# A weight load moves from SyncE's queue to ScalarE's, between two square roots

## The chip, the cores and the metric

One Trainium2 chip, 8 NeuronCores, one launch. Every core runs the same program on 256 of the 2048 rows and holds its own copy of all weights in device memory; the cores exchange nothing. The metric is the device time in microseconds of the slowest core. Each core has TensorE (PE), VectorE (DVE), ScalarE (ACT), GpSimd (POOL) and SyncE (SP). DMA transfers are issued by an engine's sequencer and carried out by the core's 16 DMA engines.

## The reference, cut to what matters

```python
xn = _layernorm(x, axis=-1)
# s: a Taylor-like block plus a float FFN (F = 1248)
approx_up = xn @ up_w.T
delta = xn @ gate_w.T - local_point
approx_out = approx_up @ local_approx_output.T + sum_over_6_orders(...)
s = approx_out + (silu(xn @ ffn_gate_w.T) * (xn @ ffn_up_w.T)) @ ffn_down_w.T
# g: silu of an FFN with ternary integer weights and scales (F = 1792)
g = _silu(_L0_ffn_ref(xn, gate_t, up_t, down_t, gate_s, up_s, down_s))
x = x + s * g
```

x is 2048 x 512 in float32. The weights of the two FFNs are read once by each core.

## The kernel before, in words

Both FFNs are cut into tiles of 128 hidden units: 14 integer tiles ("A") and 10 float tiles ("B"). The 24 tiles are called units and run in the written order `ORDER = "BBBABAABAABAABABAABAAAAB"`, so units 0, 1 and 2 are the first three float tiles. A unit's weights are a chunk of 1536 columns of `raw`: 512 for gate, 512 for up, 512 for down. `raw` has six such buffers.

**Float units.** ScalarE copies each third of a chunk into a rounded `whi` (L288), VectorE subtracts to get the remainder `wlo` (L377). Gate and up are three passes of four matmuls each on TensorE: whi by xhi, whi by xlo, wlo by xhi (L513). Unit u's down products run after the gate and up of unit u + 2 (L603). The rows x are split in the same way into `xhi` and `xlo`.

**The start.** SyncE issues, without a wait, the two halves of x (`xrow`, L208), the local projection's weights (`lraw`, L210: two loads for the distance, one for the projection), gate and up of unit 0 (L213), the small vector table `vecs` (L219), gate and up of unit 1 and of unit 2 (L213), the down thirds of units 0 to 2 (L216) around the whole chunk of unit 3 (L224), and from then on whole chunks (L236) and fuse weights (L239), the later ones behind waits for a free buffer. The first three units' gate-and-up loads each have a semaphore of their own, `s_part[u][0]`; a load adds 16 to it.

VectorE takes the statistics of the two row tiles (L353, L357). ScalarE takes the square root of tile 0's variance (L298), the negated mean (L300), and the square root of tile 1's (L298 again). It then loads the table for silu (L301), copies two quarters of the turned x (L304), rounds the projection weights once they have landed (L307), rounds gate and up of unit 0, makes the 16-bit form of x (L312), and rounds gate and up of unit 1. VectorE's own order is similar: x's parts, the projection's remainder (L369), the remainders of unit 0, `delta` and `up` (L396, L398), the remainders of unit 1. The second square root is what VectorE's reciprocal (L361) and the normalised rows of tile 1 (L364) wait for, and through them the transposes (L629).

TensorE multiplies 23 idle tiles, transposes x, computes distance and projection from the local weights (L518, L513), then the gate and up of unit 0, then of unit 1, and so on. Gate and up of unit 1 wait for both halves of the split weights of that unit.

Every queue runs its work in the order in which it is written. No scheduler is involved.

Of the kernel before, what the change touches and what calls it, by code (L numbers as in the profile page):

```python
# [25 lines left out]
CW = KT * P  # L26
CHUNK = 3 * CW
# [37 lines left out]
def build(nc, x, wA, wB, wlocal, wfuse, vec, dscale, out):  # L65
    with ExitStack() as ctx:
        def sb(name, shape, dt):
            return ctx.enter_context(nc.sbuf_tensor(name, shape, dt))
# [4 lines left out]
        def sem(name):  # L73
            return ctx.enter_context(nc.semaphore(name))
# [17 lines left out]
        raw = sb("raw", [P, RAW, CHUNK], F32)  # L92
# [42 lines left out]
        s_part = [[sem(f"s_part{u}_{p}") for p in range(2)] for u in range(SPLIT)]  # L135
# [48 lines left out]
        def banks(u):  # L184

            return pair[(u + 1) % 2]

        def landed(u, part):
            if u < SPLIT:
                return s_part[u][part // 2], 16  # L190
            return s_raw[u % RAW], 16 * (u // RAW + (u % RAW >= SPLIT))

        def both(n):

            return slice(2 * n, 2 * n + 2)

        @block.sync
        def _(sp):
            def source(u):
                n = NTH[u]  # L200
                return (wA if ORDER[u] == "A" else wB)[:, n * CHUNK:(n + 1) * CHUNK]

            def target(u):
                to = raw[:, u % RAW, :]
                return to.bitcast(I32) if ORDER[u] == "A" else to

            for i in range(RT):
                sp.dma_start(xrow[:, i, :], x[i * P:(i + 1) * P, :]).then_inc(s_x[i], 16)  # L208
            for n, part in enumerate(LOCAL_PARTS):
                sp.dma_start(lraw[:, part], wlocal[:, part]).then_inc(s_local[n], 16)  # L210
            def gate_and_up(u):
                part = slice(0, 2 * CW)
                sp.dma_start(target(u)[:, part], source(u)[:, part]).then_inc(s_part[u][0], 16)  # L213

            def last(u):
                sp.dma_start(target(u)[:, DOWN], source(u)[:, DOWN]).then_inc(s_part[u][1], 16)  # L216

            gate_and_up(0)
            sp.dma_start(vecs[:, :], vec).then_inc(s_vec, 16)  # L219
            gate_and_up(1)  # L220
            gate_and_up(2)
            last(0)

            sp.dma_start(target(SPLIT), source(SPLIT)).then_inc(s_raw[SPLIT % RAW], 16)  # L224
            last(1)
            last(2)
            for u in range(SPLIT + 1, UNITS):
                before = u - RAW
                if before >= 0:
                    if ORDER[before] == "A":  # L230
                        sp.wait_ge(s_int, NTH[before] + 1)
                        sp.wait_ge(s_wdown, NTH[before] + 1)
                    else:
                        for p in range(3):
                            sp.wait_ge(s_wlo[p], NTH[before] + 1)
                sp.dma_start(target(u), source(u)).then_inc(s_raw[u % RAW], 16)  # L236
                if u in FUSE_AFTER:
                    m = FUSE_AFTER[u]
                    sp.dma_start(fraw[:, m, :], wfuse[:, m * H:(m + 1) * H]).then_inc(s_fuse[m], 16)  # L239
            sp.dma_start(dsb[:, :], dscale).then_inc(s_ds, 16)  # L240

            for n, (i, cols) in enumerate(RESULTS):
                sp.wait_ge(s_res, n + 1)
                sp.dma_start(out[i * P:(i + 1) * P, cols], res[:, i, cols]).then_inc(s_out[n], 16)
            for n in range(len(RESULTS)):
                sp.wait_ge(s_out[n], 16)
# [27 lines left out]
        @block.scalar  # L274
        def _(act):
            def integers_down(u):
                a = NTH[u]
                act.wait_ge(*landed(u, 2))
                if a >= WD:
                    act.wait_ge(s_down, UNIT_A[a - WD] + 1)  # L280
                act.activation(wdown[:, a % WD, :], raw[:, u % RAW, DOWN].bitcast(I32), ACT.Copy).then_inc(s_wdown, 1)  # L281

            def weights_high(u, p):
                b = NTH[u]
                act.wait_ge(*landed(u, p))
                if b >= WB and p == 0:
                    act.wait_ge(s_down, UNIT_B[b - WB] + 1)
                act.activation(whi[:, b % WB, PARTS[p]], raw[:, u % RAW, PARTS[p]], ACT.Copy).then_inc(s_whi[p], 1)  # L288

            def fuse_high(m):  # L290
                act.wait_ge(s_fuse[m], 16)
                act.activation(fhi[:, m, :], fraw[:, m, :], ACT.Copy).then_inc(s_fhi, 1)

            act.wait_ge(s_eps, 1)
            act.activation(unused[:, 0:1], eps[:, :], ACT.Sqrt)
            for i in range(RT):
                act.wait_ge(s_ag, i + 1)
                act.activation(rstd[:, i:i + 1], mv[:, i, 1:2], ACT.Sqrt, bias=eps[:, 0:1]).then_inc(s_sd, 1)  # L298
                if i == 0:
                    act.activation(negm[:, :], mv[:, 0, 0:1], ACT.Copy, scale=-1.0).then_inc(s_neg, 1)  # L300
            act.activation(unused[:, 1:2], eps[:, :], ACT.Silu)  # L301
            for k in (1, 3):
                act.wait_ge(s_T, k + 1)
                act.activation(xhi[:, k, :], turned[:, k, 0:ROWS], ACT.Copy).then_inc(s_xhi_act, 1)  # L304
            act.wait_ge(s_local[2], 16)
            for part in PROJECTION_HALVES:
                act.activation(lhi[:, part], lraw[:, part], ACT.Copy).then_inc(s_phi, 1)  # L307
            weights_high(0, 0)
            weights_high(0, 1)
            for n in range(2):  # L310
                act.wait_ge(s_xlo, n + 1)
                act.activation(xhi16[:, both(n), :], turned[:, both(n), 0:ROWS], ACT.Copy, scale=XS).then_inc(s_xhi16, 1)  # L312
            weights_high(1, 0)
            weights_high(1, 1)
            for u in range(UNITS):
                coming = ORDER[u + 2] if u + 2 < UNITS else None
                if u == UNIT_A[0]:
                    act.wait_ge(s_scales, 2)
                act.wait_ge(s_gate, u + 2)
                act.activation(sg[:, u % 2, :], banks(u)[0][:, 0:ROWS], ACT.Silu,  # L320
                               scale=vecs[:, GSC + NTH[u]:GSC + NTH[u] + 1] if ORDER[u] == "A" else 1.0).then_inc(s_silu, 1)
                if coming == "B":
                    weights_high(u + 2, 0)
                act.wait_ge(s_free, u + 2)
                if u >= HB:
                    act.wait_ge(s_down, u - HB + 1)
                act.activation(hhi[:, u % HB, :], h32[:, u % 2, :], ACT.Copy).then_inc(s_hhi, 1)  # L327
                if coming == "A":
                    integers_down(u + 2)
                if coming == "B":  # L330
                    weights_high(u + 2, 1)
                if u < SPLIT:
                    weights_high(u, 2)
                if coming == "B" and u + 2 >= SPLIT:
                    weights_high(u + 2, 2)
                if u in FUSE_AFTER:
                    fuse_high(FUSE_AFTER[u])
            for i in range(RT):
                act.wait_ge(s_ascaled, i + 1)
                act.activation(g[:, i, :], g[:, i, :], ACT.Silu).then_inc(s_g, 1)  # L340
# [347 lines left out]
```

## Time and profile before

| | us |
|---|---|
| median of 3 runs | 107.16 (106.11 to 107.22) |
| profiled execution, device time | 107.6 |
| its span on the slowest core (core 3) | 105.8 |
| spans of the eight cores | 103.7 to 105.8 |
| TensorE busy on core 3 | 99.8 (94%) |
| VectorE, ScalarE, GpSimd busy | 71.8, 53.0, 6.2 |

The page shows one core, the slowest. Busy shares are over the span. A row of the timeline gives the start of a group of like instructions, their time, the engine, the line, what is written and read, and in brackets the idle time before it with what ended it. A "q" behind an engine's name is its sequencer: an SPq row at a DMA is the issuing of the transfer, not the transfer. Half of the work of understanding this kernel is to see when each load of the first 20 us is used.

### The profile page before, as it was taken

What the parts mean: (1) busy time and instruction counts of PE and PEld (TensorE: products, weight loads), DVE (VectorE), ACT (ScalarE), POOL (GpSimd) and SP (SyncE); (2) the same over time, 40 slices, a digit from 0 to 9 for tenths busy, and PEclk for the clock granted to TensorE, in tenths of its full rate; (3) what the DMA queues carried; (4) which work ended last, traced back from release to release, by engine and by line L of the source; (5) the groups of instructions that cost most, each with busy time, mean ns of one, the idle gap of its engine ahead of it and who ended that gap; (6) DMA issues with size and microseconds to landing.
All of it is one profiled execution on the core that took longest, in us unless ns stands there. A gap on an engine that the chain in (4) does not pass through costs nothing.

```text
span 105.8 us, 1914 instructions; the slowest of 8 cores (103.7 to 105.8 us)
## 1 busy us (share of the span) xinstructions
PE 99.8 (94%) x702; PEld 86.1 (81%) x702; DVE 71.8 (68%) x153; ACT 53.0 (50%) x114; POOL 6.2 (6%) x15
## 2 busy tenths in 40 slices
PE   6979979999999999999999999999999999999970
PEld 4738869988977898898889898889887889888970
DVE  0497569948987964995596975397677796603441
ACT  5183758249448617843765664556456734230000
POOL 2073450000000000000000000000000000000000
PEclk9999999999999999999999999999999999999999
DMA  2989999999999999999999999999100000000211
GB/s 62 256 136 267 289 297 339 311 321 297 297 303 307 282 321 351 314 283 317 339 331 336 292 330 319 332 304 353 77 0 0 6 0 0 3 0 0 99 50 50
DMA packets 6344, 22.67 MB, mean 214 GB/s; under 512 B 832, under 2 KB 1344, under 8 KB 6336
## 3 DMA queue, kind: packets, MB, share of 16 engines
q1 hardware_dynamic: 6336, 22.57, 68.4%
q8 instruction: 5, 0.08, 0.3%
q14 instruction: 3, 0.02, 0.1%
HBM read 22.04 MB, written 0.52 MB: 213 GB/s over the span
## 4 chain that ended last, share of the span: by engine, by line
PE 82%; DMA 9%; SPq 3%; DVE 1%; issue 1%; ACT 1%; DVEq 0%
PE gate L513 24%; PE turned L603 24%; PE up L513 23%; DMA raw<-in_wB 9%; PE turned L611 7%; PE gate L611 2%; SPq L210 1%; PE turned L615 1%; SPq L208 1%; DVE wlo L377 1%; ACT whi L288 1%; DVE late L489 0%; SPq L219 0%; SPq L213 0%; DVE xn L503 0%
## 5 line engine op out<-in xcount | busy, mean ns | idle before, releaser
L377 DVE TENSOR_TENSOR wlo<-raw,whi 128x512 fp32r<-128x512 f32 x30 | 19.7, 686 | 4.6 <-ACT whi L288 4.2
L327 ACT ACTIVATE hhi<-h 128x256 fp32r<-128x256 f32 x24 | 10.0, 418 | 24.5 <-DVE h L455 24.5
L288 ACT ACTIVATE whi<-raw 128x512 fp32r<-128x512 f32 x30 | 17.5, 618 | 4.0 <-DMA raw<-in_wB 4.0
L603 PE MATMUL turned<-wdown,hhi 128*128 128x512 f32 x28 | 11.7, 416 | 0.0
L455 DVE SCALAR_TENSOR_TENSOR h<-up,vecs,sg 128x256 f32<-128x256 f32 x14 | 6.7, 481 | 7.1 <-PE up L513 7.0
L603 PE MATMUL turned<-wdown,hlo 128*128 128x512 f32 x28 | 11.0, 393 | 0.0
L468 DVE TENSOR_TENSOR hlo<-h,hhi 128x256 fp32r<-128x256 f32 x24 | 10.0, 419 | 1.0 <-ACT hhi L327 1.0
L385 DVE TENSOR_SCALAR wint<-raw 128x1024 f16<-128x1024 int32 x14 | 9.5, 682 | 0.0
L281 ACT ACTIVATE wdown<-raw 128x512 fp32r<-128x512 int32 x14 | 8.6, 617 | 0.0
L513 PE MATMUL gate<-xhi,wint 128*128 128x256 f16 x56 | 8.6, 275 | 0.0
L513 PE MATMUL up<-xhi,wint 128*128 128x256 f16 x56 | 8.4, 273 | 0.0
L513 PE MATMUL up<-xlo,wint 128*128 128x256 f16 x56 | 8.4, 273 | 0.0
L513 PE MATMUL gate<-xlo,wint 128*128 128x256 f16 x56 | 8.4, 273 | 0.0
L320 ACT ACTIVATE sg<-gate,vecs 128x256 f32<-128x256 f32 x14 | 6.5, 464 | 2.7 <-PE gate L513 2.7
L513 PEld LDWEIGHTS gate<-xhi,wint 128*128 128x128 f16 x56 | 4.3, 98 | 4.1 <-DVE h L455 2.8
L513 PEld LDWEIGHTS gate<-xhi,whi 128*128 128x128 f32 x40 | 5.9, 188 | 2.1 <-issue 0.9
L603 PE MATMUL turned<-whi,hhi 128*128 128x512 f32 x18 | 7.6, 421 | 0.0
L513 PE MATMUL gate<-xhi,whi 128*128 128x256 f32 x40 | 6.6, 287 | 1.0 <-DVE wlo L377 0.7
L455 DVE SCALAR_TENSOR_TENSOR h<-up,sg 128x256 f32<-128x256 f32 x10 | 4.2, 423 | 4.7 <-PE up L513 4.6
L603 PE MATMUL turned<-wlo,hhi 128*128 128x512 f32 x18 | 7.1, 394 | 0.0
L603 PE MATMUL turned<-whi,hlo 128*128 128x512 f32 x18 | 7.0, 391 | 0.0
L513 PE MATMUL gate<-xlo,whi 128*128 128x256 f32 x40 | 6.3, 279 | 0.0
(109 smaller groups left out, 193.9 us busy)
## 6 DMA issues: line engine op xcount, KB each, us to landing
raw<-in_wA SPq DMA_DIRECT2D x14, 768.0 KB, 11.5
raw<-in_wB SPq DMA_DIRECT2D x7, 768.0 KB, 12.5
fraw<-in_wfuse SPq DMA_DIRECT2D x7, 256.0 KB, 13.0
raw<-in_wB SPq DMA_DIRECT2D x3, 512.0 KB, 10.0
raw<-in_wB SPq DMA_DIRECT2D x3, 256.0 KB, 12.1
xrow<-in_x SPq DMA_DIRECT2D x2, 256.0 KB, 3.5
lraw<-in_wlocal SPq DMA_DIRECT2D x2, 128.0 KB, 3.4
lraw<-in_wlocal SPq DMA_DIRECT2D x1, 256.0 KB, 6.6
```

What stands on the lines that cost most here:

```text
L208: sp.dma_start(xrow[:, i, :], x[i * P:(i + 1) * P, :]).then_inc(s_x[i], 16)
L281: act.activation(wdown[:, a % WD, :], raw[:, u % RAW, DOWN].bitcast(I32), ACT.Copy).then_inc(s_wdown, 1)
L288: act.activation(whi[:, b % WB, PARTS[p]], raw[:, u % RAW, PARTS[p]], ACT.Copy).then_inc(s_whi[p], 1)
L320: act.activation(sg[:, u % 2, :], banks(u)[0][:, 0:ROWS], ACT.Silu, scale=vecs[:, GSC + NTH[u]:GSC + NTH[u] + 1] if ORDER[u] == "A" else 1 ...
L327: act.activation(hhi[:, u % HB, :], h32[:, u % 2, :], ACT.Copy).then_inc(s_hhi, 1)
L377: dve.tensor_tensor(wlo[:, b % WB, part], raw[:, u % RAW, part], whi[:, b % WB, part].bitcast(F32), ALU.subtract).then_inc(s_wlo[p], 1)
L385: dve.tensor_scalar(wint[:, a % INTS, :], raw[:, u % RAW, 0:2 * CW].bitcast(I32), 1.0, None, ALU.mult)\
L455: dve.scalar_tensor_tensor(out=h32[:, u % 2, :], in0=banks(u)[1][:, 0:ROWS], scalar=vecs[:, USC + NTH[u]:USC + NTH[u] + 1] if ORDER[u] == ...
L468: dve.tensor_tensor(hlo[:, u % HB, :], h32[:, u % 2, :], hhi[:, u % HB, :].bitcast(F32), ALU.subtract)\
L513: ins = pe.matmul(bank[:, 0:ROWS], w[:, k * P:(k + 1) * P], rows[:, k, :], start=(first and k == 0), stop=(final and k == KT - 1))
L603: ins = pe.matmul(acc[i][:, :], h[:, u % HB, i * P:(i + 1) * P], w, start=(n == 0 and p == 0), stop=(last and p == len(passes) - 1))
L611: pe.matmul(bank, a[:, m, rows], w[:, m, cols], start=(start and m == 0 and p == 0), stop=False)
```

## The change

SyncE no longer issues gate and up of unit 1. ScalarE issues that load, with the same source, destination, size (512 KB) and semaphore, after the negated mean and ahead of the second square root. A DMA issued by ScalarE goes into ScalarE's own queue. Nothing is computed differently.

```diff
             gate_and_up(0)
             sp.dma_start(vecs[:, :], vec).then_inc(s_vec, 16)
-            gate_and_up(1)
             gate_and_up(2)
             last(0)
...
                 act.activation(rstd[:, i:i + 1], mv[:, i, 1:2], ACT.Sqrt, bias=eps[:, 0:1]).then_inc(s_sd, 1)
                 if i == 0:
                     act.activation(negm[:, :], mv[:, 0, 0:1], ACT.Copy, scale=-1.0).then_inc(s_neg, 1)
+
+                    act.dma_start(raw[:, 1, 0:2 * CW], wB[:, CHUNK:CHUNK + 2 * CW]).then_inc(s_part[1][0], 16)
```

SyncE's queue at the start of the program, before (gate-and-up loads are `raw<-in_wB 128x1024`, down thirds `128x512`):

```order
1 L208 DMA xrow<-in_x 128x512 x2
2 L210 DMA lraw<-in_wlocal 128x256 x2
3 L210 DMA lraw<-in_wlocal 128x512
4 L213 DMA raw<-in_wB 128x1024
5 L219 DMA vecs<-in_vec 128x35
6 L213 DMA raw<-in_wB 128x1024 x2
7 L216 DMA raw<-in_wB 128x512
8 L224 DMA raw<-in_wA 128x1536
```

The same place on SyncE with the change:

```order
4 L213 DMA raw<-in_wB 128x1024
5 L219 DMA vecs<-in_vec 128x35
6 L213 DMA raw<-in_wB 128x1024
7 L216 DMA raw<-in_wB 128x512
8 L223 DMA raw<-in_wA 128x1536
```

One of the three gate-and-up loads is gone; everything behind it moves up by one place.

ScalarE's first instructions with the change (line numbers of the changed kernel):

```order
3 L297 ACTIVATE rstd<-mv,eps 128x1
4 L299 ACTIVATE negm<-mv 128x1
5 L301 DMA raw<-in_wB 128x1024
6 L297 ACTIVATE rstd<-mv,eps 128x1
7 L302 ACT_TABLE_LOAD
8 L302 ACTIVATE unused<-eps 128x1
9 L305 ACTIVATE xhi<-turned 128x256 x2
10 L308 ACTIVATE lhi<-lraw 128x256 x2
```

Row 5 is new; the second square root (row 6) and all behind it on ScalarE now follow the issue of a DMA.

## Rows read from the trace of the kernel before

**Rows 1.** The page of the slowest core: busy times, and DMA share in 40 slices.

```profile
PE 99.8 (94%) x702; PEld 86.1 (81%) x702; DVE 71.8 (68%) x153; ACT 53.0 (50%) x114; POOL 6.2 (6%) x15
...
DMA  2989999999999999999999999999100000000211
```

**Rows 2.** Spans and granted clocks of single cores.

```profile
core 1: 105.3 us, clock 0.997
core 2: 104.7 us, clock 1.000
core 3: 105.8 us, clock 1.000
...
core 7: 103.7 us, clock 1.000
```

**Rows 3.** The chain that ended last, core 3: start, length, what.

```profile
3.98 10.04 DMA raw<-in_wB
...
14.05 0.64 ACT whi L288
...
14.81 0.70 DVE wlo L377
...
15.65 1.64 PE gate L513 x12
```

**Rows 4.** SyncE's sequencer on core 3: start, time, issues.

```profile
3.98 0.93 SPq L213 DMA_DIRECT2D raw<-in_wB  x2
4.95 2.09 SPq L216 DMA_DIRECT2D raw<-in_wB  x1
```

**Rows 5.** The page's DMA issues: count, KB each, median us from issue to landing.

```profile
xrow<-in_x SPq DMA_DIRECT2D x2, 256.0 KB, 3.5
```

**Rows 6.** Timeline of core 3, all engines, single rows.

```profile
5.01 0.29 ACT L298 ACTIVATE rstd<-mv,eps 128x1 f32<-128x1 f32 x1 [2.79 <-DVE mv L357]
5.21 0.19 ACT L300 ACTIVATE negm<-mv 128x1 f32<-128x1 f32 x1
...
5.90 0.29 ACT L298 ACTIVATE rstd<-mv,eps 128x1 f32<-128x1 f32 x1 [0.49 <-DVE mv L357]
...
7.83 0.92 PE L518 MATMUL gate<-xhi,lhi 128*128 128x256 f32 x4
...
9.14 0.73 ACT L307 ACTIVATE lhi<-lraw 128x256 fp32r<-128x256 f32 x2 [0.89 <-DMA lraw<-in_wlocal]
...
11.14 1.15 ACT L288 ACTIVATE whi<-raw 128x512 fp32r<-128x512 f32 x2 [1.27 <-DMA raw<-in_wB]
...
11.83 0.74 PE L513 MATMUL gate<-xhi,whi 128*128 128x256 f32 x4 [0.23 <-ACT whi L288]
11.93 0.64 POOL L268 TENSOR_SCALAR minus<-vecs 128x6 f32<-128x6 f32 x1 [3.03 <-DMA vecs<-in_vec]
12.20 1.06 ACT L312 ACTIVATE xhi<-turned 128x512 f16<-128x512 f32 x2
...
18.67 0.71 PE L513 MATMUL gate<-xhi,whi 128*128 128x256 f32 x4
```

**Rows 7.** Stretches of core 3: busy us by engine, clock, DMA share, GB/s.

```profile
5.40:7.90 2.50, 1.81 (x12) 0.97 (x10) 2.39 (x9) 1.98 (x6) 2.00 (x4) 1.00 0.85 137
10.50:13.00 2.50, 2.27 (x20) 2.06 (x19) 1.29 (x3) 1.86 (x4) 0.99 (x2) 1.00 0.95 283
...
18.67:80.00 61.33, 61.33 (x450) 53.29 (x450) 46.52 (x98) 35.07 (x76) 0.00 (x0) 1.00 0.90 289
```

**Rows 8.** TensorE on core 7, timeline: local work, start of units 0 and 1.

```profile
7.83 0.93 PE L518 MATMUL gate<-xhi,lhi 128*128 128x256 f32 x4
...
10.97 0.63 PE L513 MATMUL gate<-xhi,whi 128*128 128x256 f32 x4
...
13.77 0.63 PE L513 MATMUL gate<-xhi,whi 128*128 128x256 f32 x4
```

**Rows 9.** TensorE on core 2, timeline: the start of unit 2.

```profile
17.64 0.63 PE L513 MATMUL gate<-xhi,whi 128*128 128x256 f32 x4
```

**Rows 10.** TensorE on core 1, timeline: the start of unit 1.

```profile
15.08 0.71 PE L513 MATMUL gate<-xhi,whi 128*128 128x256 f32 x4 [0.21 <-DVE wlo L377]
```

## The prediction

> **What bounds the kernel now.** I read the page first: TensorE is busy for 99.8 of 105.8 us and the DMA share is at 9 tenths from the second slice to the 28th [rows 1]. So two resources are full, and the question is which one a moved load touches. The stretches answer it: from 18.67 us, where TensorE starts unit 2, to 80 us it is busy 61.33 of 61.33 us at a granted clock of 1.00, with DMA at 0.90 and 289 GB/s [rows 7]. Nothing waits for a load there. From unit 2 on the end is fixed by TensorE: 105.8 - 18.67 = 87.1 us on core 3, and 104.7 - 17.64 = 87.1 us on core 2 [rows 2, 6, 9]. Hence my measure for the change is the moment at which TensorE starts unit 2, on the slowest core.
>
> Next the chain that ended last: it hangs on the load of unit 1's gate and up, issued at 3.98 us and landed 10.04 us later, then 0.64 us on ScalarE, 0.70 us on VectorE, and TensorE at 15.65 us [rows 3]. The timeline shows what is ahead of it: the projection's weights land at 9.14, unit 0's gate and up at 11.14, `vecs` at 11.93; TensorE starts unit 0 at 11.83, the first time that it waits for ScalarE's whi [rows 6]. The loads land in the order of issue. An unhindered unit 0 takes TensorE 13.77 - 10.97 = 2.80 us [rows 8], so on core 3 unit 1 could have started at 11.83 + 2.80 = 14.63 and started 1.02 us later, for the load that the change moves.
>
> **Removed from SyncE.** One issue of about 0.47 us, half of the 0.93 us of two [rows 4]. It was followed by an issue that took 2.09 us [rows 4], so this sequencer runs ahead of the data; DMA is busy 0.85 to 0.95 of the time [rows 7], and the issues behind move up by 0.47 us without their data coming sooner on a full path. I cost this at nothing; the cover is the backlog, and if it went, each issue would be 0.47 us early, a gain.
>
> **Added to ScalarE.** The negated mean ends at 5.21 + 0.19 = 5.40 us, the second square root starts at 5.90 after a wait for VectorE [rows 6]. No row shows ScalarE issuing a DMA; the nearest are SyncE's, 0.47 us and 2.09 us [rows 4]. With 0.47 the issue fits into the idle 0.50 us. With 2.09 the square root starts at about 7.5, 1.6 us late, and with it the reciprocal, the rows of tile 1, the transposes and TensorE's local work (7.83 us, becoming 9.4 us). On core 7 that work takes 10.97 - 7.83 = 3.14 us up to unit 0 [rows 8], so unit 0 could start at 12.6 us. I take 0.47, the ordinary issue. It turns out not to matter for the sum: below, unit 0 starts at 13.8 us anyway, and that later load is the cover for either value.
>
> **Moved: the place of the load among the others.** This is the term that counts. At 5.40 us SyncE's queue still holds the projection's weights, unit 0's load, `vecs`, unit 2's load and more. In its own queue unit 1's load is behind none of them. A load needs at most 3.5 us from issue to landing for 256 KB [rows 5], of which 0.262 MB at 283 GB/s [rows 7] are 0.9 us; so about 2.5 us at most are start-up, and its data flow from 7.9 us at the latest. On core 3 unit 0's load had then 11.14 - 7.9 = 3.2 us to go. If both queues are served in turn, each gets half the DMA path until unit 1's 512 KB are through, and all these bytes go ahead of unit 0's last ones. What do 512 KB cost? 0.524 MB at 283 GB/s are 1.85 us; from `vecs` at 11.93 to unit 1's landing at 14.05 it is 2.1 us [rows 3, 6]. I take 2.0 us. As 2.0 is less than 3.2, unit 0's load is late by the whole of it: 11.14 + 2.0 = 13.1 us. The projection's load is late also, by up to 2.0 us (11.1 us instead of 9.14), and its TensorE work then ends about 2.5 us later (9.14 to 11.6), at 13.6 us: just under unit 0's start.
>
> The Trainium skill, DMA: Bandwidth & Descriptors, section Queues, rings and completion order, says that a DMA engine takes the queues that have work in turn and drains a whole packet of one before it switches. It calls 9 to 17 descriptors typical for a packet. If a packet held an engine's whole part of a load, then by that rule an engine already in unit 0's part would finish it first; on an engine still at the projection, unit 1's part would go ahead of unit 0's, and the sum would stay.
>
> **The sum, core 3.** Unit 0 starts at 13.1 + 0.69 (11.14 to 11.83) = 13.8, against 11.83 [rows 6]. Unit 1 is now limited by the later of two: TensorE is free at 13.8 + 2.8 = 16.6; and ScalarE, whose order is unit 0's whi (1.15 us), 16-bit x (1.06 us), unit 1's whi [rows 6], reaches unit 1's whi at 13.1 + 2.15 = 15.25, after which 15.65 - 14.05 = 1.6 us pass to TensorE's start [rows 3], so 16.85. Unit 1 starts at 16.8, 1.15 us later than 15.65, although its own load has landed long before. Unit 2 follows in 2.8 to 3.0 us (18.67 - 15.65 = 3.02 before): 19.7 on 18.67, **+1.1 us**. The gain of 1.02 us at unit 1 and the loss of 2.0 us at unit 0 are both in it. The other cores gain less, as they waited less at unit 1 (core 1 started it at 15.08 [rows 10], core 7 not at all [rows 8]), so they move by 1 to 2 us and the field closes up.
>
> The profiled execution took 107.6 us, 1.8 over its span, and lies 0.4 above the median of 107.16. So 108.7 by its own time, and **108.3 us** on the median.
>
> **The rivals.**
>
> A, *shared path* (the forecast): +0.6 to +2.0 around +1.1, which is 107.8 to 109.2. For it: a backlog of some 6 us on one queue (issue at 3.98, landing at 14.03 [rows 3]). Chance 0.53.
>
> B, *no loss, no gain*: ScalarE's issue is held up behind SyncE's 2.09 us one, or its data come in turn behind unit 0's load. Then unit 0 is late by the square root only, at 12.6 us at the worst, unit 1 follows at 15.4 to 15.6, against 15.65: between -0.3 and +0.4, or 107.1. Against it: the data would have to start after about 9.1 us, 3.7 us after the negated mean. Chance 0.22.
>
> C, *faster*: two queues move more than one in this stretch. 5.40 to 7.90 us has only 137 GB/s at a DMA share of 0.85 [rows 7], so these engines are occupied, not productive. If unit 1's load filled that hole, unit 0 would stay at 11.83, unit 1 start at 14.63 (14.9 by ScalarE's order) and unit 2 at 17.4 to 17.7 on core 3, beside 17.64 on core 2 [rows 9]: 1.0 us under 18.67, or 106.1. It decides if unit 0's load is late by less than about 0.9 us. Chance 0.18.
>
> The Trainium skill, in the same page under Issuing engines are not separate DMA queues, speaks against C: transfers from all issuing engines run on the same 16 DMA engines and interleave, and a second issuer saves only sequencer time. By that the hole would not be filled.
>
> D, *slower still*: mixing two streams lowers the rate. At 137 GB/s [rows 7] unit 1's 0.524 MB cost 3.8 us instead of 2.0, unit 2 starts at 21.5, and the time is 107.16 + 2.9 = 110.1. The later loads would then also be late. Chance 0.07.
>
> **How the numbers follow.** A difference of 1%, 1.07 us, is what this kernel's runs can tell from none (they span 1.1 us). Of A, 0.40 lie over 108.23 and 0.13 below; with D that makes slower 0.47. B gives 0.20 to the same and 0.02 to faster, C 0.05 and 0.13: same 0.38, faster 0.15. The range 106.1 to 109.4 takes in A, B and the upper half of C, and leaves out D and about 0.1 of C. A alone is 107.8 to 109.2.
>
> **What would show it.** Under A, unit 0's whi on the slowest core waits for its DMA to about 13 us, the wait of unit 1's whi for a DMA is gone, and the chain hangs on unit 0's or the projection's load instead of unit 1's. ScalarE's DMA row lasts about 0.5 us and the second square root stays within 0.5 us of 5.90. Unit 2 starts at 19 to 20 us and is 87.1 us from the end. A landing of unit 0's load near 11 us refutes the shared path; a stretch of 5.4 to 7.9 us with well over 137 GB/s would be C's sign. The forecast is also wrong if TensorE, now idle for up to 2 us ahead of unit 0, came back at a lower granted clock; no row shows that, as all its rows here stand at 1.00 [rows 7].

## The result and the profile after

The changed kernel takes 111.86 us (median of 5 runs, four of them 111.05 to 112.64) against 106.49 us of the kernel before in the same comparison: a ratio of **1.047, 95% interval 1.042 to 1.052**. In some runs of most kernels here, the one before included, two or more cores stand at a mean clock near 0.83 and the time is above 118 us; all ratios leave these out. The change made the kernel slower by some 5 us, where I had forecast slower by 1.1 us. The time lies outside my range (106.1 to 109.4).

The page of the slowest core, core 6 in this execution (112.64 us, span 110.9 us): busy times, TensorE in 40 slices, its granted clock, the DMA share, and the queues.

```profile
PE 102.0 (92%) x702; PEld 88.7 (80%) x702; DVE 71.8 (65%) x153; ACT 53.1 (48%) x114; POOL 6.1 (6%) x15
...
PE   6989913999999999999999999999999999999980
...
PEclk9999995569999999999999999999999999999999
DMA  2999999956589999999999999995000000000211
...
q1 hardware_dynamic: 6192, 22.04, 62.0%
q10 hardware_dynamic: 144, 0.52, 1.5%
```

TensorE has a hole in slices 6 and 7 (13.9 to 19.4 us) and a granted clock near half in slices 7 to 9. q1 is SyncE's queue, q10 ScalarE's, with the one load. TensorE's busy time grew by 2.2 us over [rows 1] with the same 702 matmuls: these are slower matmuls, not more of them. The eight spans are 105.7 to 110.9 us, against 103.7 to 105.8 before.

The chain that ended last on core 6: start, length, what.

```profile
4.96 11.81 DMA raw<-in_wB
...
16.79 0.64 ACT whi L287
...
17.55 0.70 DVE wlo L378
...
18.39 2.90 PE gate L514 x12
```

It is the chain of [rows 3] again, hanging on the same load. That load now lands at 16.77 us instead of 14.02, and the first gate passes behind it take 2.90 us where they took 1.64.

The timeline of core 6, the rows that answer to [rows 4, 6].

```profile
4.95 0.29 ACT L297 ACTIVATE rstd<-mv,eps 128x1 f32<-128x1 f32 x1 [2.73 <-DVE mv L358]
4.96 0.40 ACTq L301 DMA_DIRECT2D raw<-in_wB  x1
...
6.13 0.29 ACT L297 ACTIVATE rstd<-mv,eps 128x1 f32<-128x1 f32 x1 [0.80 <-DVE mv L358]
...
10.17 1.16 ACT L287 ACTIVATE whi<-raw 128x512 fp32r<-128x512 f32 x2 [1.07 <-DMA raw<-in_wB]
...
11.22 0.63 PE L514 MATMUL gate<-xhi,whi 128*128 128x256 f32 x4
...
16.79 1.15 ACT L287 ACTIVATE whi<-raw 128x512 fp32r<-128x512 f32 x2 [4.50 <-DMA raw<-in_wB]
...
18.39 1.20 PE L514 MATMUL gate<-xhi,whi 128*128 128x256 f32 x4 [4.18 <-DVE wlo L378]
```

Unit 0's gate and up are not late (10.17 us; 11.14 on core 3 before). ScalarE issues the DMA in 0.40 us, beside its first square root, and the second one waits for VectorE as before. Unit 1's weights come 6.6 us behind unit 0's, and TensorE stands still for 4.18 us. On core 3 before it stood still for 0.73 us at this place, and ran unit 1 at full clock (timeline, stretch):

```profile
15.65 0.71 PE L513 MATMUL gate<-xhi,whi 128*128 128x256 f32 x4 [0.73 <-DVE wlo L377]
...
15.65:18.67 3.02, 3.02 (x25) 2.87 (x25) 2.99 (x8) 2.36 (x5) 0.00 (x0) 1.00 1.01 336
```

Stretches of core 6: the wait, unit 1, and the long rest; columns as in [rows 7].

```profile
16.80:18.00 1.20, 0.00 (x0) 0.00 (x0) 0.45 (x1) 1.20 (x3) 0.00 (x0) 0.65 1.01 350
18.40:23.60 5.20, 5.20 (x24) 5.20 (x25) 4.37 (x10) 2.17 (x5) 0.00 (x0) 0.50 0.85 295
23.65:80.00 56.35, 56.35 (x411) 49.31 (x411) 41.63 (x87) 32.40 (x70) 0.00 (x0) 1.00 0.86 285
```

The granted clock falls during the wait and stands at 0.50, the 1.2 GHz level, through all of unit 1; from unit 2 on it is 1.00 again. So the loss on core 6 against core 3 before adds up in two terms: unit 1 starts at 18.39 instead of 15.65 (**2.74 us**) and takes 23.65 - 18.39 = 5.26 us instead of 3.02 (**2.24 us**). Together 4.98, of 5.1 us of span. The rest, 110.9 - 23.65 = 87.2 us, is what it was. On core 7 the clock was at 0.50 at another place, from 7.7 to 11.1 us, behind a late second tile of x (5.85 us); that core's span is 105.7 us.

### The profile page after: what moved, and what is told of

Its sections match the earlier page's. It is cut to its first block, busy times and chain, and to the rows that moved or that the text cites. A ratio compares the mean times of both kernels' runs of the same rounds, so it can differ in the third digit from the quotient of the medians.

```text
span 110.9 us, 1914 instructions; the slowest of 8 cores (105.7 to 110.9 us)
## 1 busy us (share of the span) xinstructions
PE 102.0 (92%) x702; PEld 88.7 (80%) x702; DVE 71.8 (65%) x153; ACT 53.1 (48%) x114; POOL 6.1 (6%) x15
## 4 chain that ended last, share of the span: by engine, by line
PE 81%; DMA 14%; DVE 2%; ACT 1%; issue 0%; DVEq 0%
PE gate L514 24%; PE up L514 23%; PE turned L604 23%; DMA raw<-in_wB 11%; PE turned L612 7%; DMA xrow<-in_x 3%; PE gate L612 2%; PE turned L616 1%; DVE wlo L378 1%; DVE bn L354 1%; ACT whi L287 1%; DVE late L490 0%; DVE xn L504 0%; PE gate L616 0%; DVE mv L358 0%
## 5 line engine op out<-in xcount | busy, mean ns | idle before, releaser
L287 ACT ACTIVATE whi<-raw 128x512 fp32r<-128x512 f32 x30 | 17.5, 617 | 5.6 <-DMA raw<-in_wB 5.6
L514 PEld LDWEIGHTS gate<-xhi,whi 128*128 128x128 f32 x40 | 6.5, 210 | 5.0 <-issue 4.4
## 6 DMA issues: line engine op xcount, KB each, us to landing
raw<-in_wB SPq DMA_DIRECT2D x7, 768.0 KB, 11.1
raw<-in_wB SPq DMA_DIRECT2D x3, 256.0 KB, 12.2
raw<-in_wB ACTq DMA_DIRECT2D x1, 512.0 KB, 11.8
```

What stands on the lines that cost most here:

```text
L514: ins = pe.matmul(bank[:, 0:ROWS], w[:, k * P:(k + 1) * P], rows[:, k, :], start=(first and k == 0), stop=(final and k == KT - 1))
```

## Why does the load land late?

From the packets and the semaphore steps of all eight cores I took three times, as means over the cores: when the first packet of ScalarE's queue starts, and when the loads land.

| us, mean of 8 cores | first packet | unit 0 | unit 1 | unit 2 | unit 0 down |
|---|---|---|---|---|---|
| before | | 10.2 | 12.6 | 14.4 | 15.7 |
| changed | 9.0 | 9.6 | 14.6 | 13.1 | 15.0 |

The load issued at 4.3 to 5.0 us moves its first byte at 9.0, about when unit 0's load is through. Then it shares the path with unit 2's load and unit 0's down third and needs 5.5 us for 512 KB. The packets of core 6 by queue (packets, MB, share of the 16 engines), from 5 to 9.7 us and from 9.7 to 16.8 us:

```profile
q1 hardware_dynamic: 634, 1.14, 96.9%
...
q1 hardware_dynamic: 526, 1.64, 73.5%
q10 hardware_dynamic: 144, 0.52, 24.0%
```

In the first stretch there is no packet of ScalarE's queue at all; in the second it gets a quarter of the engines' time. Behind this stand two claims: (1) a load of the second queue waits behind loads that SyncE issued before it, though not behind all of them (unit 2's was issued earlier too, and lands beside it), and then shares the path with SyncE's loads; (2) the late landing and the clock behind the gap are the whole loss. The rivals were a second queue slow by itself, an order of no importance, and a clock that is a bystander. The experiments took them one by one.

## Experiments on the second queue

**ScalarE's issue moved to the front.**

```diff
             act.activation(unused[:, 0:1], eps[:, :], ACT.Sqrt)
+            act.dma_start(raw[:, 1, 0:2 * CW], wB[:, CHUNK:CHUNK + 2 * CW]).then_inc(s_part[1][0], 16)
```

(and not behind the negated mean). Expected: 

> The changed kernel with ScalarE's issue moved up to about 2.2 us, right behind its warm-up square root and ahead of the first real one. Theory 'equal shares once both queues are filled': its data start at about 4 us and land at 8 to 9 us, ahead of unit 0's; the distance and projection weights and unit 0's load are late by up to 2 us (unit 0's at 11.5 to 12 us), as I had forecast for the change itself; unit 2 starts about 1 us later than before: 107 to 108.5. Rival 'ScalarE's load always comes behind what SyncE has queued': it lands at 12 us or later, unit 0's load stays at 9.6 to 10.2 us, and the time is within 1 us of before or slower.

Measured: 1.036 (1.028 to 1.045). First packets at 2.8 us, landing at 7.3; x's second tile at 7.8 instead of 4.7, the projection's weights at 9.7 instead of 8.3, unit 0's load at 11.1 instead of 10.2. On core 3 (VectorE's statistics, TensorE's first real work):

```profile
7.58 0.69 DVE L354 BATCH_NORM_STATS2 bn<-xrow 128x6 f32<-128x512 f32 x1 [2.63 <-DMA xrow<-in_x]
...
8.93 1.09 PE L627 MATMUL turned<-ident,xn 128*128 128x128 f32 x4 [3.37 <-DVE xn L365]
```

ScalarE's queue is not slow: issued at 1.06 us, it is moving bytes 1.7 us later. Equal shares at once held: between its first packet and its landing SyncE's queue moved 0.49 MB beside its 0.52. I had missed the worst victim: the local weights were 1.4 us late and unit 0's load 0.9, but x's second tile 3 us. TensorE idled 3.37 us, and the transposes and local work behind it ran at half clock:

```profile
8.90:13.00 4.10, 4.07 (x19) 3.82 (x20) 3.67 (x9) 3.90 (x9) 3.94 (x8) 0.50 1.02 328
```

Hence 3.6% and not the 1% expected.

**SyncE holds its later loads back**, until unit 0's have landed, or only until the negated mean.

```diff
+            sp.wait_ge(s_part[0][0], 16)      # the long hold; the short one: sp.wait_ge(s_neg, 1)
             gate_and_up(2)
             last(0)
```

Long hold, expected: 

> The changed kernel, but SyncE waits until unit 0's gate and up have landed before it issues unit 2's and all behind it. Theory 'shared from unit 0 on': unit 1's load on ScalarE's queue is late because it shares the DMA engines with unit 2's and the following loads; alone it lands about 11.6 to 12.2 us, unit 1 starts without a wait at about 13.8 us; unit 2's load, issued at about 9.7, lands near 13.5 and costs little: 106 to 108. Its first packets tell what held them back before: with few loads of SyncE queued they start at 6 to 7.5 us if they were held behind SyncE's queued loads, and at 8.2 to 9.8 us as now if ScalarE's queue is slow to start or unit 0's load alone is in front. Rival 'ScalarE's queue is slow by itself': it lands at 14 or later again and the time is 111 or more.

Short hold, expected: 

> The changed kernel, but SyncE waits for ScalarE's negated mean (about 5.2 us) before it issues unit 2's gate and up and all behind it, so that ScalarE's issue of unit 1's load comes ahead of these and only behind unit 0's load and the vector table. Theory 'a load of the second queue comes behind the loads that were issued before it, and then shares': first packets at about 8.1 us, as with the long hold (now 9.2), landing at 12.5 to 13.3 us instead of 14.6 since half of the path goes to unit 2's load; no core falls to half clock behind unit 0; 106.8 to 108.5. Rival 'which loads of SyncE were issued first does not matter, only that they share': first packets at 9.2, landing at 14 to 14.6, 110 to 112.

Measured, long hold: 1.009 (1.004 to 1.015), first packets at 8.1, landing at 11.2. Short hold: 1.011 (1.005 to 1.017), first packets at 8.0, landing at 13.1. Core 0 of the long hold, packets by queue from 5 to 8.2 us and from 8.2 to 11.6 us:

```profile
q1 hardware_dynamic: 208, 0.55, 88.3%
...
q10 hardware_dynamic: 144, 0.52, 42.7%
q1 hardware_dynamic: 209, 0.23, 25.6%
```

Nothing else being queued behind, the load takes 3.1 us and not 5.5. So of the 3.4 us between the landings of the long hold and of the changed kernel the sharing is 2.4 us, and the later first packet the rest. The short hold gives the same first packet, but SyncE's queue moves about 1 MB beside it, twice its own 0.52, and the landing is back at 13.1. Core 0 of the short hold, packets by queue from 8 to 12.9 us:

```profile
q1 hardware_dynamic: 429, 0.99, 62.9%
q10 hardware_dynamic: 143, 0.52, 34.2%
```

With unit 2's load and unit 0's down third issued ahead of it (the change), the first packet comes 1 us later still. The rival of a queue slow by itself falls. That no core would fall to half clock in the short hold was a miss: in the profiled execution (108.93 us, not in the ratio) core 5 did, and was the slowest. Its timeline and stretch of unit 1:

```profile
15.60 0.71 PE L515 MATMUL gate<-xhi,whi 128*128 128x256 f32 x4 [1.78 <-DVE wlo L379]
...
15.60:19.91 4.31, 4.31 (x25) 4.31 (x25) 4.28 (x10) 2.06 (x5) 0.00 (x0) 0.63 1.01 339
```

The long hold is not free: the loads behind it land later (unit 3's at 18.9 us, against 17.6 in the changed kernel and 18.5 in the kernel before), and core 0 has TensorE busy for 71.89 of 72.96 us behind unit 2's start, where [rows 7] show no idle time.

**SyncE waits before unit 0's load.**

```diff
+            sp.wait_ge(s_neg, 1)
             gate_and_up(0)
```

Expected: 

> The changed kernel, but SyncE waits for the negated mean already before unit 0's gate and up, so that at ScalarE's issue (about 4.9 us) only x and the local weights are queued. Theory 'behind what was issued before': the first packets come at 5.5 to 6.8 us and not at 8.1 or 9.2; unit 1's load lands at 8.5 to 10 us and unit 0's at 11 to 12.5 us, so the time is 108 to 111. Rival 'the DMA engines are slow to take up ScalarE's queue once they are at work': first packets at 8 us or later whatever SyncE has queued.

Measured in one execution: 109.73 us. First packets at 6.3 us, unit 1's load at 11.8 (9.7 to 12.8 by core), unit 0's at 12.5. The first packet followed the emptier queue, which was the question; the landing was later than I had it, as the two loads shared from start to end. Unit 0 started at 12.5 to 13.7 us, behind waits of 1.46 to 2.57 us on TensorE, and on five of eight cores most of it ran at half clock.

| kernel | SyncE's loads issued earlier and still to land | first packet | unit 1 lands |
|---|---|---|---|
| front | x's first tile | 2.8 | 7.3 |
| wait before unit 0 | local weights | 6.3 | 11.8 |
| short hold | the same, unit 0, table | 8.0 | 13.1 |
| long hold | the same, unit 0, table | 8.1 | 11.2 |
| changed | the same, unit 2, unit 0 down | 9.0 | 14.6 |

The first packet moves with what was issued ahead, the time from there to the landing with what SyncE's queue moves beside it. But the load does not wait for all that was issued ahead. At its first packet SyncE's queue had moved 0.21 MB of 0.26 (front), 0.96 of 1.05 (wait before unit 0), 1.38 and 1.45 of 1.59 (short and long hold), and in the changed kernel 1.71 MB of 2.4 (2.1 on the two cores where ScalarE issued ahead of unit 0's down third), means of the cores: there most of unit 2's load was still to come. Why it overtook these bytes and not the others is open. Where in the path from sequencer to DMA engines the load waits, these runs can't say.

## Experiments on what the late landing costs

**One queue, unit 1's load behind unit 2's; and behind unit 0's down third too.**

```diff
-            gate_and_up(1)
             gate_and_up(2)
+            gate_and_up(1)      # the first kernel
             last(0)
+            gate_and_up(1)      # the second kernel, instead
```

The first, expected: 

> SyncE issues unit 2's gate and up before unit 1's; ScalarE issues nothing. Theory 'late landing': all that the change does is to land unit 1's load at about 14.6 us (mean of the cores) instead of 12.6; here it takes the place of unit 2's load in one queue, whose landing was 14.4 us before, so unit 1 starts about as late as in the changed kernel, on some cores the granted clock falls to half after the gap on TensorE, and the time is 110 to 112.5. Rival 'second queue': the loss comes from having two queues or from ScalarE issuing (slower transfers, late square root); then one queue with another order costs at most the 2 us of the late load with no more than that, 107 to 109.

The second, expected: 

> The kernel before with unit 1's gate and up moved behind unit 0's down third in SyncE's queue; ScalarE issues nothing. Its landing should be at 14.7 to 15.1 us (where unit 0's down third lands in the kernels so far), as late as in the changed kernel (14.6 to 14.8). Theory 'late landing and the clock behind it are all of the loss': 3 to 5% slower than before, with cores whose gap ahead of unit 1 is 2 us or more at half clock behind it. Rival 'the second queue costs something of its own': 1.5 to 2.5% slower and every core at full clock.

Measured, first: 1.012 (1.001 to 1.022), unit 1's load at 13.5 us, all cores at full clock. The load was not as late as assumed (14.4), so this decides nothing between the theories. It puts 0.9 us of lateness at about 1.2 us, with an interval of 0.1 to 2.3 us.

Second: **1.043 (1.038 to 1.048)**, landing at 15.0 us, seven of eight cores at half clock behind unit 0. ScalarE issues nothing here. Timeline of core 0, and its stretch of unit 1:

```profile
15.88 1.15 ACT L288 ACTIVATE whi<-raw 128x512 fp32r<-128x512 f32 x2 [3.90 <-DMA raw<-in_wB]
...
17.48 0.71 PE L513 MATMUL gate<-xhi,whi 128*128 128x256 f32 x4 [2.75 <-DVE wlo L377]
...
17.48:21.93 4.45, 4.45 (x25) 4.45 (x25) 4.37 (x10) 2.07 (x5) 0.00 (x0) 0.62 1.01 336
```

With a landing like the changed kernel's and one queue, the loss is the changed kernel's. The rival that the second queue costs something of its own falls, but for the 0.4 us by which this landing is later than 14.6.

**The gap alone.** TensorE waits ahead of unit 1 in the kernel before: for unit 0's down third, and in a second kernel for unit 3's load.

```diff
             for u in range(1, UNITS):
+                if u == 1:
+                    pe.wait_ge(s_part[0][1], 16)      # or: pe.wait_ge(s_raw[SPLIT % RAW], 16)
                 gate_up(u)
```

Short, expected: 

> The kernel before (one queue), but TensorE waits ahead of unit 1 until unit 0's down third has landed, which was at 15.7 us (14.1 to 17.0 by core): a gap on TensorE as the changed kernel has it, with no second queue and all loads in their places. Theory 'the gap alone takes the clock': unit 1 starts at 15 to 17 us, on at least one core in two runs of three the granted clock falls to half behind it, and the time is 109 to 111.5. Rival 'the second queue has a part in it': no core falls to half, and the time is 107.5 to 109, the late start alone.

Long, expected: 

> The kernel before, but TensorE waits ahead of unit 1 until the load of unit 3 has landed (17.0 to 18.2 us by core), in one queue with all loads in their places. TensorE then has a gap of 3 to 4 us on every core. Theory 'the gap takes the clock': most cores fall to half at about 17 to 18 us for 3.4 us and unit 1 takes 4.2 to 4.5 us there instead of 3.0; the time is 109.5 to 112. Rival 'not the gap, the second queue': all cores stay at full clock, 108.5 to 109.5 from the late start alone.

The short one made no gap: the down third landed at 14.8 us, TensorE idled up to 1.1 us, all cores stayed at full clock, and the time was 107.27 us in one run. It tested nothing. The long one: 1.059 (1.055 to 1.064), unit 1's load in time (12.2 us), unit 1 started at about 18.0 us, and seven of eight cores at half clock; the eighth, core 7, stood idle for 3.23 us and kept the full clock. The time, 113.26 us in the median, is above the 109.5 to 112 expected. Timeline and stretches of core 2:

```profile
18.28 0.58 PE L513 MATMUL gate<-xhi,whi 128*128 128x256 f32 x1 [3.91 <-DMA raw<-in_wA]
```

```profile
18.28:23.57 5.29, 5.29 (x25) 5.29 (x25) 0.36 (x1) 0.39 (x1) 0.00 (x0) 0.50 0.99 305
```

Unit 1 in 5.29 us at a clock of 0.50, as on core 6 of the changed kernel, with no second queue and no late load. The gap alone takes the clock, on most cores.

**Idle matmuls in the gap** of the changed kernel, run twice, the second time on one chip with the changed kernel.

```diff
+                if u == 1:
+                    pe.wait_ge(s_free, 1)
+                    for _ in range(16):
+                        pe.matmul(pair[0][0][:, 0:ROWS], idle[:, 0:P], idle[:, :], start=True, stop=True)
                 gate_up(u)
```

Expected: 

> The changed kernel, with 16 idle matmuls (about 1.7 us at full clock) on TensorE between unit 0 and unit 1, written to a bank that is free then. Theory: the load lands as late as in the changed kernel, but TensorE's gap is cut by 1.7 us, no core falls to half clock at 16 to 24 us, and of the 5.4 us lost some 2.5 to 3 come back: 108 to 109.3. Rival 'all of the loss is the wait for the load': the clock is a bystander and the time stays at 111 to 112.

Changed kernel again, expected: 

> The changed kernel once more, on the same chip as the next two, so that their shares of the loss can be read against it. Both theories: 1.04 to 1.055 of the time before, with unit 1's load landing at 14.3 to 15 us on the mean of the cores.

Idle matmuls again, expected: 

> The changed kernel with 16 idle matmuls between units 0 and 1, beside the changed kernel on one chip. Theory 'two terms, the late load and the clock': 1.5 to 2.5% under the changed kernel, 1.02 to 1.03 of before. Rival 'one term': within 1% of the changed kernel.

Measured: first 1.027 (1.015 to 1.040). Then, side by side, changed kernel 1.038 (1.035 to 1.041; three runs of 111.1 to 111.2 us), with the idle matmuls 1.019 (0.997 to 1.042; two runs, 108.6 and 109.7 us, hence the width). Core 1 with the idle matmuls, timeline:

```profile
13.84 1.92 PE L638 MATMUL gate<-idle 128*128 128x256 f16 x16
16.42 0.71 PE L514 MATMUL gate<-xhi,whi 128*128 128x256 f32 x4 [0.66 <-DVE wlo L378]
```

Unit 1 on core 1, stretches: with the idle matmuls, and in the changed kernel without them.

```profile
16.42:19.43 3.01, 3.01 (x24) 2.86 (x25) 2.98 (x8) 2.06 (x5) 0.00 (x0) 1.00 0.98 324
```

```profile
16.57:20.99 4.42, 4.42 (x24) 4.42 (x25) 4.37 (x10) 2.06 (x5) 0.00 (x0) 0.61 0.99 328
```

The start is the same within 0.15 us, the landing as late (14.8 and 14.9 us on this core), and unit 1 takes 3.01 us instead of 4.42. No core of the two profiled executions with idle matmuls was at half clock in unit 1, against 8 of 16 without them. Both times the idle matmuls give back about 1.9% of the time before; I read that as the clock's part and the rest as the late load, and the size of either is an estimate, as the intervals are wide. The idle matmuls do not keep the clock everywhere: in the first profiled execution core 4, the slowest, was at half clock from 9.2 to 12.6 us, ahead of unit 0, and in a run of 113.13 us that the ratio leaves out one core had a span of 111.3 us at a mean clock of 0.969.

What each core did before unit 1, in six profiled executions whose gap is empty (changed, changed again, short hold, both orders in one queue, the long gap; 48 cores): of 25 whose TensorE stood idle for 0 to 1.93 us ahead of unit 1, one was at half clock in it, core 5 of the short hold, after 1.78 us; of 23 that stood idle for 1.95 to 4.18 us, 22 were. Unit 1 took 2.8 to 3.0 us at full clock and 4.2 to 5.3 us on the 23 cores that fell. So a longer wait makes the fall likely, and its length alone does not settle it. In the kernel before the wait was at most 0.73 us, and no core fell.

## Two kernels with another place for the vector table

If one queue serves in order, the 17.5 KB table between units 0 and 1 delays unit 1's load, the one that the chain hangs on. I tried the table on ScalarE's queue, and behind unit 1's load on SyncE's.

```diff
-            sp.dma_start(vecs[:, :], vec).then_inc(s_vec, 16)
             gate_and_up(1)
+            sp.dma_start(vecs[:, :], vec).then_inc(s_vec, 16)      # or on ScalarE, behind its warm-up square root
```

On ScalarE, expected: 

> The kernel before, but the vector table (17.5 KB in 128 pieces of 140 bytes) is issued by ScalarE at about 2.2 us instead of by SyncE between the loads of units 0 and 1. Theory 'equal shares at once while little is queued': it lands at 4 to 5 us and costs x's second tile at most 0.4 us; the loads of units 1 and 2 land 0.4 to 0.6 us earlier, which core by core takes 0 to 0.5 us off the wait ahead of unit 1: 106.0 to 106.8, 0 to 0.5% faster. Rival 'the second queue costs the early loads more than its bytes': x's second tile is 0.5 us or more late and the time rises to 107 to 108.

Behind unit 1, expected: 

> The kernel before, with the vector table issued by SyncE behind unit 1's gate and up instead of ahead of it; one queue. Theory 'in one queue the landing follows the place': unit 1's load lands 0.4 to 0.7 us earlier (about 12.0), the table at about 12.5, still ahead of its use at 13.0: 0 to 0.5% faster, 106.0 to 106.8. Rival: the table, now late, holds back VectorE's local outputs, and the remainders of unit 1 behind them; 0.3 us or more slower.

The same, second and third time: 

> The vector table behind unit 1's load in SyncE's queue, again, for an interval. The start of unit 2 on the slowest core was 17.4 us there against 18.7 in the kernel before. Theory 'the slowest core sets the time and its late start is taken off': 0.3 to 1% faster. Rival 'cores lose as much elsewhere': within 0.3%.

 

> The vector table behind unit 1's load in one queue, for an interval against before: 0 to 1% faster if the slowest core's wait ahead of unit 1 sets the time, within 0.3% if not.

Measured: 1.002 (0.997 to 1.007) on ScalarE; behind unit 1 106.35 us in one run the first time, no ratio the second, 1.004 (1.000 to 1.007) the third. Unit 1's load landed at 11.2 to 11.8 us. In the old order it landed at 12.6 us, and at 12.1 and 12.2 in the two kernels with a wait on TensorE, so the gain is 0.3 to 1.4 us, where 0.4 to 0.7 was expected. Unit 1 mostly followed unit 0 at once; the time did not fall. The gain expected from the slowest core's start was not there, and why it was not is open. Nothing that I ran beats the kernel before.

## Why the prediction was wrong, point by point

- **What bounds the kernel, and the measure** held. Unit 2 starts at 23.65 us and the rest takes 87.2 us, forecast 87.1.
- **ScalarE's issue** at 0.47 us: 0.40 us measured, second square root unharmed. My start for it was late (5.40 us): the sequencer issues while the square root still runs, at 4.96 us.
- **The place of the load: this step failed.** I had its data flow from 7.9 us at the latest and ahead of unit 0's last bytes, so unit 0's load late by 2.0 us. It flowed from 9.0 us, unit 0's load was not late at all (9.6 against 10.2 us), and the late one was the moved load, by 2.0 us. I had taken the start-up of a load issued into an empty path [rows 5] for one issued behind a backlog, and had read a median of two loads, 3.5 us, as the most that a load needs. The 2.0 us of delay agree with mine by luck: mine were the price of 512 KB ahead of unit 0, the measured ones are a late first packet and 5.5 us of sharing with unit 2's load. As unit 1 then had no gain to set against it, the first term was 2.7 us on the slowest core and not 1.15, and the cores moved apart, where I had them close up.
- **Turns between the queues** did not start at the issue. ScalarE's queue moved nothing up to 9.0 us, and from there to its landing SyncE's queue moved 1.16 MB beside its 0.52. The rule of the Trainium skill, DMA: Bandwidth & Descriptors, section Queues, rings and completion order, speaks of queues that have work; the trace agrees with it from 9.0 us on, where packets of both queues run side by side, and I had let it start at 7.9 us.
- **The clock was left out of the sum.** I named it as a way to be wrong, ahead of unit 0 and with no price. On the slowest core it came ahead of unit 1 and cost 2.2 us, and 1.4 us on others (4.4 against 3.0 us for unit 1). With eight cores and the slowest one counting, one core with a long wait is enough.
- **Rival B** had the mechanism (data in turn behind unit 0's load) and the wrong price: I took being served in turn for the old order. It is the old order only if nobody shares afterwards. With unit 2's load on the other queue, 512 KB took 5.5 us, not 2.0. B at its real price, with the clock, is the result.
- **Rival C** (two queues fill the hole) did not happen: with the load issued first, what ScalarE's queue gained (landing at 7.3 us) x's second tile lost (4.7 to 7.8 us). The runs agree there with the Trainium skill, same page, section Issuing engines are not separate DMA queues. My sign for C misled: from 5.4 to 7.9 us core 6 moved 225 GB/s, well over 137, without one packet of ScalarE's queue. The 137 GB/s of core 3 were the lowest of the eight cores before (137 to 256), so the hole was one core's and not the kernel's. **D** (a lower rate) was not it either: its time of 110.1 us is near the measured one for another reason, and core 6 moved 297 GB/s from 10.5 to 13 us, against 283 before [rows 7].

## What to carry to other kernels

A load moved to a second queue is not by that moved ahead: here it waited behind most of what was already issued and then shared the path, and it landed 1.5 us behind unit 2's load (14.6 against 13.1 us), which is needed after it. One queue in order of need was the better schedule on this full path. Where TensorE waits, price the wait twice: the idle time, and the work behind it at half clock.

## What the runs showed of the hardware that I had not expected

- ScalarE's sequencer issues a DMA while the activation ahead of it, which does not gate it, still runs: 4.96 us, with the square root from 4.95 to 5.24 us.
- From issue to first packet ScalarE's queue took 1.7 us (1.06 to 2.8, mean of the cores) with one load on SyncE's queue, and 4.4 us (4.6 to 9.0) behind the backlog of the changed kernel.
- Sixteen idle matmuls (1.92 us), in a gap that ScalarE and VectorE filled anyway, gave back 2 of the 4 us that the change cost on that chip.
